# A two-layer conditioned transformer: GpSimd takes the add behind the layer-0 gate, ScalarE three of four widening copies

## The chip, the cores and the metric

The kernel runs on one core of a Trainium2 chip. The metric is the device time of one execution in microseconds (us). Three runs of the kernel before took 860.12, 857.47 and 862.53; their median is 860.12.

## The reference, cut to what matters

64 sequences of 64 tokens, 256 wide, go through two transformer blocks, all in fp32. Each block has 16 heads of 16, attention within a sequence, and an MLP of 1024. Block 0 scales, shifts and gates by a condition vector per sequence; block 1 only scales and shifts.

```python
# block 0 (causal)
mod = jax.nn.silu(condition) @ Wada + bada
sh_a, sc_a, gt_a, sh_m, sc_m, gt_m = jnp.split(mod, 6, axis=1)
xm = _layernorm(x, g1, be1) * (1.0 + sc_a[:, None, :]) + sh_a[:, None, :]
x = x + gt_a[:, None, :] * _attention(xm, Wqkv, Wproj, bproj)
xm = _layernorm(x, g2, be2) * (1.0 + sc_m[:, None, :]) + sh_m[:, None, :]
h = jax.nn.gelu(xm @ W1 + b1, approximate=False)
x = x + gt_m[:, None, :] * (h @ W2 + b2)
# block 1 (padding mask)
normed = _adaln(x, cond, w_adaln1, b_adaln1)
scores = jnp.einsum('blhd,bmhd->bhlm', q, k) / scale
attn = jax.nn.softmax(jnp.where(key_padding_mask[:, None, None, :], -jnp.inf, scores), axis=-1)
x = x + jnp.einsum('bhlm,bmhd->blhd', attn, v).reshape(B, L, D) @ wo.T + bo
normed = _adaln(x, cond, w_adaln2, b_adaln2)
x = x + jax.nn.gelu(normed @ w1.T + b1, approximate=False) @ w2.T + b2
```

## The kernel before, in words

The 64 sequences are cut into 8 blocks of 8 sequences, that is 512 tokens in 4 tiles of 128 rows. A step n does the attention of block n % 8 in layer n // 8 and, interleaved with it, the MLP of the block of step n - 1. So there are 17 steps: step 0 has no MLP, step 16 has no attention, steps 1 to 8 have an MLP of layer 0, steps 9 to 16 one of layer 1. The orders of all engines are written out by hand; each engine runs its own list, and semaphores join them. Large products are made of three passes over high and rest parts of the operands (fp32r), which is why every operand has a `_hi` and a `_lo` tile.

Within a step the 8 sequences go through attention in 4 couples, g = 0 to 3. For each of the 8 score banks VectorE subtracts row maxima (`shift`, lines 756 and 759), ScalarE takes exps (980), TensorE transposes the probabilities (433), ScalarE copies them out (985), TensorE multiplies with the values (461). The division by the row sums goes beside it: VectorE adds the sums (764) and takes reciprocals of a couple, `recip`, 128 x 16 (769); each is written 16 times, once for each value of its head, into `wide`, 128 x 256 (772); TensorE transposes `wide` (`spread_recips`, 448), ScalarE copies the result to `spread` (990), and VectorE multiplies it into the attention numerator, `attnT` (778). `recip` and `wide` have one buffer each. TensorE projects `attnT` (468); VectorE multiplies the gate (784, layer 0), adds the residual (791) and takes statistics for the next norm (648).

The MLP's down product goes tile by tile into two banks in turn (`down`, 513); tile 2 may begin when VectorE has read tile 0. For layer 0 VectorE multiplies a tile by the gate into `gated_m`, which has two buffers (797), and adds it into the residual `x_attn` in place (803); in layer 1 it adds straight from the bank (803 too). What is added to (`res_m_ready`) GpSimd has prepared: residual plus gate times bias (1150 and 1152). The finished tile (`mlp_out`) is stored by SyncE, to DRAM between the layers in layer 0, and its buffer is used again two steps later.

Also within a step, the norm of the next block is made: statistics on VectorE (648 to 659, `ve_a`), the power -1/2 on GpSimd (`rstd_a`, 1133), `xn` on VectorE (665, four tiles), transposes on TensorE (349, first three tiles, then the fourth), scale and shift on VectorE (676 and 682), high part on ScalarE (1020), rest part on VectorE (`xm_lo`, 696). TensorE's q and k products of the next step (363) need these. The same chain for the MLP's norm (`ve_m`, `rstd_m`) ends a step.

GpSimd's list in a step is: half of the attention's residual tiles; the rest parts of the MLP's hidden tiles (1170); two MLP and two attention residual tiles; two more MLP tiles; in step 7 the rest part of layer 1's q, k, v weights (1158); `rstd_a` in two parts; in step 8 the rest part of layer 1's first MLP weights (1158); `rstd_m` in two parts. ScalarE's list behind the gelus is, for g = 2 and 3: the two probability copies of the couple, for g = 2 two exps, the copy to `spread`, for g = 2 two more exps.

Of the kernel before, what the change touches and what calls it, by code (L numbers as in the profile page):

```python
# [80 lines left out]
def build(nc, a, out):  # L81
    with ExitStack() as ctx:
# [560 lines left out]
        def _(dve):  # L643
# [122 lines left out]
            def recips(n, g):  # L766
                wait(dve, sums_done, 2 * (NT * n + g + 1))
                wait(dve, wide_ready, NT * n + g)
                dve.reciprocal(recip[:, :], sums[:, g % 2, :, :, :].rearrange("p x u e -> p (x u e)")).then_inc(recip_ready, 1)
                wait(dve, recip_ready, NT * n + g + 1)  # L770
                wait(dve, spread_done, NT * n + g)
                dve.tensor_copy(wide[:, :, :], recip[:, :].unsqueeze(2).to_broadcast([P, H, HD])).then_inc(wide_ready, 1)
# [20 lines left out]
            def add_down(m, l, b, t, banks=bank_l):  # L793
                wait(dve, down_done, NT * m + t + 1)
                if l == 0:
                    wait(dve, gate_m_loaded, 32 * (b + 1))
                    dve.tensor_tensor(gated_m[:, t % 2, :], banks[t % 2][:, 0:D], gate_m[:, t, :], ALU.mult).then_inc(down_gated, 1)  # L797
                    wait(dve, down_gated, NT * b + t + 1)
                    src = gated_m[:, t % 2, :]
                else:  # L800
                    src = banks[t % 2][:, 0:D]
                wait(dve, res_m_ready, NT * m + t + 1)
                dve.tensor_tensor(x_attn[m % 2][:, t, :], src, x_attn[m % 2][:, t, :], ALU.add).then_inc(mlp_out, 1)
# [152 lines left out]
        def _(act):  # L956
# [29 lines left out]

            def read_spread(n, t):
# [59 lines left out]
            def step(st):  # L1047
# [54 lines left out]
                for g in range(2, BS // 2):  # L1102
                    read_probsT(n, 2 * g - 2)
                    read_probsT(n, 2 * g - 1)
                    if g == 2:
                        exps(n, 4)
# [8 lines left out]
                    if n == NB and g == 2:  # L1115
                        act.wait_ge(up_done, MC * NB)
                        weights_hi(stage_w1[1], w1, w1_loaded[1], w1_hi[1])
                read_probsT(n, 6)
# [9 lines left out]
        def _(pool):  # L1128
# [12 lines left out]
            def residual(i, l, b, kind, tiles=range(NT)):  # L1141
# [6 lines left out]
                for t in tiles:  # L1148
# [3 lines left out]
                    pool.tensor_tensor(x[:, t, :], x[:, t, :], gate_bias[:, t % 2, :] if l == 0 else bias, ALU.add).then_inc(ready, 1)  # L1152

# [28 lines left out]
            def step(st):  # L1182
# [22 lines left out]
                residual(n, l, b, "a", (2, 3))  # L1205
                if st.mlp:
                    residual(*st.mlp, "m", (2, 3))
                if n == NB - 1:
                    weights_rest(stage_wqkv[1], wqkv, wqkv_hi[1], wqkv_lo[1])
                if st.nxt and n > 0:  # L1210
                    for part in range(2):
                        rstd_attn(n + 1, part)
                if n == NB:
                    weights_rest(stage_w1[1], w1, w1_hi[1], w1_lo[1])
                for part in range(2):
                    rstd_mlp(n, part)

# [58 lines left out]
```

## Time and profile before

The page is of one profiled execution. It took 859.45 us, 857.4 of it the span from the first instruction to the last.

| What | Value |
|---|---|
| Profiled execution | 859.45 us |
| Span | 857.4 us |
| Mean granted TensorE clock | 0.992 |
| TensorE (PE) busy | 822.5 us, 96% |
| VectorE (DVE) busy | 703.0 us, 82% |
| ScalarE (ACT) busy | 500.9 us, 58% |
| GpSimd (POOL) busy | 375.8 us, 44% |
| Chain that ended last | PE 68%, DVE 17%, issue 6%, ACT 6%, POOL 1% |

Busy is the time in which an engine had an instruction under way. The chain is followed back from the last instruction: at each step to what released it, or to the instruction before it on its engine. In a timeline, the bracket at the end of a row is the engine's idle time before it and what ended that.

### The profile page before, as it was taken

The page shows a single profiled execution, that of the slowest core. Times are in us where ns is not written, and L with a number is a line of the kernel's source. Part 1 is how long each engine was busy: PE and PEld are TensorE (multiplying, and loading weights), DVE is VectorE, ACT ScalarE, POOL GpSimd, SP SyncE. Part 2 cuts the span into 40 slices and gives each one's busy share as a digit, 9 for nine tenths or more (in the row PEclk, how much of TensorE's full clock was granted, in tenths as well). Part 3 has the DMA queues.
Part 4 walks back from the last instruction along what each step waited for, and adds up shares of the span by engine and source line. Part 5 has one row for each costly group of instructions (what it writes and reads, how often), then busy time and mean ns, then how long its engine had stood idle before and what let it go on. Part 6 is the DMA issues. An engine that isn't in the chain of part 4 may idle for free.

```text
span 857.4 us, 20026 instructions
## 1 busy us (share of the span) xinstructions
PE 822.5 (96%) x7572; PEld 708.2 (83%) x7572; DVE 703.0 (82%) x1670; ACT 500.9 (58%) x916; POOL 375.8 (44%) x402
## 2 busy tenths in 40 slices
PE   8869999999999999999998999999999999999998
PEld 7757888888888888888787878898888879898887
DVE  7777898888989899898988877888888888888750
ACT  4525838375483846648475484756648484765833
POOL 3602816437272553817437181432616153251624
PEclk9989999999999999999999999999999999999999
DMA  9401021030302103030120301001010100100000
GB/s 316 114 1 50 2 71 67 2 99 2 99 2 49 52 2 99 2 99 2 59 70 1 103 1 36 19 2 53 2 54 2 53 2 2 53 2 26 2 26 25
DMA packets 32975, 36.87 MB, mean 43 GB/s; under 512 B 2224, under 2 KB 30640, under 8 KB 32880
## 3 DMA queue, kind: packets, MB, share of 16 engines
q1 hardware_dynamic: 32880, 35.60, 14.0%
q8 instruction: 60, 0.98, 0.5%
q14 instruction: 35, 0.29, 0.1%
HBM read 27.08 MB, written 8.52 MB: 42 GB/s over the span
## 4 chain that ended last, share of the span: by engine, by line
PE 68%; DVE 17%; issue 6%; ACT 6%; POOL 1%; DMA 1%; DVEq 0%; POOLq 0%; SPq 0%; ACTq 0%
PE bank_l L513 16%; PE bank_l L363 8%; PE bank_t L363 7%; PE bank_s L363 5%; PE bank_o L468 5%; PE bank_s L420 5%; PE bank_t L433 4%; PE bank_o L461 4%; PE bank_o L363 4%; DVE sums L764 3%; ACT hid_full L1000 2%; PE bank_o L448 2%; DVE row_max L756 2%; PE bank_l L493 2%; PE bank_s L349 2%
## 5 line engine op out<-in xcount | busy, mean ns | idle before, releaser
L1170 POOL TENSOR_TENSOR hid_lo<-hid_full,hid_hi 128x512 fp32r<-128x512 f32 x128 | 162.7, 1302 | 78.3 <-ACT hid_hi L1012 78.3
L513 PE MATMUL bank_l<-w_hi,hid_hi 128*128 128x256 f32 x480 | 143.4, 299 | 0.1
L513 PE MATMUL bank_l<-w_lo,hid_hi 128*128 128x256 f32 x480 | 133.7, 279 | 0.0
L513 PE MATMUL bank_l<-w_hi,hid_lo 128*128 128x256 f32 x480 | 133.7, 279 | 0.0
L985 ACT ACTIVATE probsT<-bank_t 128x512 f32<-128x512 f32 x128 | 69.8, 598 | 94.0 <-PE bank_t L433 94.0
L980 ACT ACTIVATE probs<-probs 128x512 f32<-128x512 f32 x128 | 75.5, 628 | 47.4 <-DVE probs L759 47.3
L756 DVE TENSOR_REDUCE row_max<-bank_s 128x8 f32<-128x512 f32 x128 | 87.7, 685 | 10.6 <-PE bank_s L420 9.0
L513 PEld LDWEIGHTS bank_l<-w_hi,hid_hi 128*128 128x128 f32 x480 | 90.8, 189 | 5.1 <-DVE gated_m L797 1.9
L1133 POOL TENSOR_TENSOR rstd_m<-ve_m,half_neg 128x3 f32<-128x3 f32 (+1 forms) x32 | 23.3, 728 | 160.4 <-DVE ve_m L659 160.4
L759 DVE TENSOR_TENSOR probs<-bank_s,row_max 128x512 f32<-128x512 f32 x128 | 88.5, 691 | 4.4
L513 PEld LDWEIGHTS bank_l<-w_lo,hid_hi 128*128 128x128 f32 x480 | 91.2, 190 | 0.0
L513 PEld LDWEIGHTS bank_l<-w_hi,hid_lo 128*128 128x128 f32 x480 | 90.8, 189 | 0.0
L764 DVE TENSOR_REDUCE sums<-probs 128x8 f32<-128x512 f32 x128 | 81.2, 676 | 0.5
L990 ACT ACTIVATE spread<-bank_o 128x256 f32<-128x256 f32 x64 | 24.7, 386 | 93.2 <-PE bank_o L448 91.6
L1012 ACT ACTIVATE hid_hi<-hid_full 128x512 fp32r<-128x512 f32 x128 | 77.8, 633 | 1.2
L468 PE MATMUL bank_o<-wproj,attnT 128*128 128x256 f32 x256 | 69.3, 394 | 8.3 <-DVE attnT L778 8.3
L778 DVE TENSOR_TENSOR attnT<-bank_o,spread 128x256 f32<-128x256 f32 x64 | 27.2, 424 | 60.0 <-ACT spread L990 59.6
L420 PEld LDWEIGHTS bank_s<-kpar,qsel 64*128 64x128 f32 x1024 | 67.8, 189 | 1.7
L1000 ACT ACTIVATE hid_full<-bank_l,cols 128x512 f32<-128x512 f32 x96 | 64.8, 691 | 7.4 <-PE bank_l L363 4.3
L433 PE MATMUL bank_t<-ident,probs 128*128 128x128 f32 x512 | 69.0, 279 | 0.0
L420 PE MATMUL bank_s<-kpar,qsel 64*128 64x128 f32 x1024 | 67.5, 272 | 0.0
L433 PEld LDWEIGHTS bank_t<-ident,probs 128*128 128x128 f32 x512 | 59.6, 144 | 5.6 <-issue 0.4
(154 smaller groups left out, 2024.1 us busy)
## 6 DMA issues: line engine op xcount, KB each, us to landing
x_in<-in_x SPq DMA_DIRECT2D x8, 512.0 KB, 6.6
gate_a<-gate_table SPq DMA_DIRECT2D x16, 256.0 KB, 4.2
gate_m<-gate_table SPq DMA_DIRECT2D x16, 256.0 KB, 5.2
between_layers<-x_attn SPq DMA_DIRECT2D x8, 512.0 KB, 5.8
x_in<-between_layers SPq DMA_DIRECT2D x8, 512.0 KB, 5.1
out<-x_attn SPq DMA_DIRECT2D x7, 512.0 KB, 3.2
stage<-in_w SPq DMA_DIRECT2D x2, 1024.0 KB, 10.9
early<-in_wada SPq DMA_DIRECT2D x1, 1024.0 KB, 8.0
```

The costliest lines, as they stand in the source:

```text
L363: mm = pe.matmul(out_, lhs(k, w, x), rhs(k, w, x), start=(i == 0), stop=(i == len(passes) - 1))
L420: mm = pe.matmul(bank_s[u][:, at:at + P].rearrange("p (e k) -> p e k", e=2), qsel[r, j, s, :, :].rearrange("p a q -> p (a q)"), kpar[r, j, ...
L433: mm = pe.transpose(bank_t[x % 2][:, i * P:(i + 1) * P], probs_of(n, x)[:, i * P:(i + 1) * P], ident[:, :])
L468: mm = pe.matmul(bank_o[0][:, 0:D], attnT[:, k, t * P:(t + 1) * P], wproj[l][:, k, :], start=(k == 0), stop=(k == KT - 1))
L513: mm = pe.matmul(bank[:, 0:D], hid[x][:, c, t * P:(t + 1) * P], w2[w][:, c, :], start=(c == x == w == 0), stop=(c == MC - 1 and x == 1))
L756: dve.tensor_reduce(row_max[:, x % 2, :], src, AX.X, ALU.max).then_inc(max_done, 1)
L759: dve.tensor_tensor(at, src, row_max[:, x % 2, :].unsqueeze(2).to_broadcast([P, H // 2, S]), ALU.subtract).then_inc(shifted, 1)
L764: dve.tensor_reduce(sums[:, g % 2, :, x % 2, :], probs_of(n, x).rearrange("p (x e k) -> p x e k", e=2, k=S), AX.X, ALU.add).then_inc(sums_ ...
L980: act.activation(probs_of(n, s), probs_of(n, s), ACT.Exp, scale=SCALE).then_inc(probs_ready, 1)
L1000: act.activation(hid_full[:, c % 4, :], up_bank(c)[:, :], ACT.Gelu, bias=col(f"b1_{l}", c)).then_inc(gelu_done, 1)
L1012: act.activation(hid[0][:, c, :], hid_full[:, c % 4, :], ACT.Copy).then_inc(hid_hi_done, 1)
L1170: pool.tensor_tensor(hid[1][:, c, :], hid_full[:, c % 4, :], hid[0][:, c, :].bitcast(F32), ALU.subtract).then_inc(hid_lo_done, 1)
```

## The change

Two pieces of VectorE's work move. In layer 0, VectorE still multiplies the gate, but GpSimd adds the product to the residual (`add_gated`), one tile at each of four places in its list: before `rstd_a`, behind it, before `rstd_m`, behind it. VectorE's multiplication of tile t now waits until the add of tile t - 2 has freed its `gated_m` buffer, by way of `mlp_out`. And for couples 1 to 3 ScalarE makes `wide` (`widen`): couple 1 behind the probability copies of its own couple and before the exps of bank 4, couples 2 and 3 before the probability copies of their own couple. Couple 0 stays on VectorE. VectorE still takes all reciprocals.

```diff
--- before.py
+++ after.py
@@ -767,8 +767,10 @@
                 wait(dve, sums_done, 2 * (NT * n + g + 1))
                 wait(dve, wide_ready, NT * n + g)
                 dve.reciprocal(recip[:, :], sums[:, g % 2, :, :, :].rearrange("p x u e -> p (x u e)")).then_inc(recip_ready, 1)
-                wait(dve, recip_ready, NT * n + g + 1)
-                wait(dve, spread_done, NT * n + g)
+                if g > 0:
+                    return
+                wait(dve, recip_ready, NT * n + 1)
+                wait(dve, spread_done, NT * n)
                 dve.tensor_copy(wide[:, :, :], recip[:, :].unsqueeze(2).to_broadcast([P, H, HD])).then_inc(wide_ready, 1)
 
             def divide(n, t):
@@ -794,13 +796,13 @@
                 wait(dve, down_done, NT * m + t + 1)
                 if l == 0:
                     wait(dve, gate_m_loaded, 32 * (b + 1))
+                    wait(dve, mlp_out, NT * m + max(t - 1, 0))
                     dve.tensor_tensor(gated_m[:, t % 2, :], banks[t % 2][:, 0:D], gate_m[:, t, :], ALU.mult).then_inc(down_gated, 1)
-                    wait(dve, down_gated, NT * b + t + 1)
-                    src = gated_m[:, t % 2, :]
-                else:
-                    src = banks[t % 2][:, 0:D]
+                    return
                 wait(dve, res_m_ready, NT * m + t + 1)
-                dve.tensor_tensor(x_attn[m % 2][:, t, :], src, x_attn[m % 2][:, t, :], ALU.add).then_inc(mlp_out, 1)
+                if m == NB and t == 0:
+                    wait(dve, mlp_out, NT * NB)
+                dve.tensor_tensor(x_attn[m % 2][:, t, :], banks[t % 2][:, 0:D], x_attn[m % 2][:, t, :], ALU.add).then_inc(mlp_out, 1)
 
 
             dve.wait_ge(setup_exp, 1)
@@ -984,6 +986,11 @@
                 wait(act, pv_done, NT * n + s // 2)
                 act.activation(probsT[:, s % 2, :], bank_t[s % 2][:, :], ACT.Copy).then_inc(probsT_ready, 1)
 
+            def widen(n, g):
+                wait(act, recip_ready, NT * n + g + 1)
+                wait(act, spread_done, NT * n + g)
+                act.activation(wide[:, :, :], recip[:, :].unsqueeze(2).to_broadcast([P, H, HD]), ACT.Copy).then_inc(wide_ready, 1)
+
             def read_spread(n, t):
                 wait(act, spread_done, NT * n + t + 1)
                 wait(act, attnT_ready, NT * n + t)
@@ -1100,9 +1107,12 @@
                     exps(n, 2)
                     exps(n, 3)
                 for g in range(2, BS // 2):
+                    if g == 3:
+                        widen(n, 2)
                     read_probsT(n, 2 * g - 2)
                     read_probsT(n, 2 * g - 1)
                     if g == 2:
+                        widen(n, 1)
                         exps(n, 4)
                         exps(n, 5)
                     read_spread(n, g - 1)
@@ -1115,6 +1125,7 @@
                     if n == NB and g == 2:
                         act.wait_ge(up_done, MC * NB)
                         weights_hi(stage_w1[1], w1, w1_loaded[1], w1_hi[1])
+                widen(n, 3)
                 read_probsT(n, 6)
                 read_probsT(n, 7)
                 read_spread(n, 3)
@@ -1151,6 +1162,12 @@
                         wait(pool, gated, NT * b + t + 1)
                     pool.tensor_tensor(x[:, t, :], x[:, t, :], gate_bias[:, t % 2, :] if l == 0 else bias, ALU.add).then_inc(ready, 1)
 
+            def add_gated(m, t):
+
+                wait(pool, down_gated, NT * m + t + 1)
+                wait(pool, res_m_ready, NT * m + t + 1)
+                pool.tensor_tensor(x_attn[m % 2][:, t, :], gated_m[:, t % 2, :], x_attn[m % 2][:, t, :], ALU.add).then_inc(mlp_out, 1)
+
             def weights_rest(stages, w, hi, lo):
 
                 for k in range(KT):
@@ -1203,17 +1220,26 @@
                         hidden_rest(m, c)
                     residual(*st.mlp, "m", (0, 1))
                 residual(n, l, b, "a", (2, 3))
+                mlp_l0 = st.mlp and lm == 0
                 if st.mlp:
                     residual(*st.mlp, "m", (2, 3))
+                if mlp_l0:
+                    add_gated(m, 0)
                 if n == NB - 1:
                     weights_rest(stage_wqkv[1], wqkv, wqkv_hi[1], wqkv_lo[1])
                 if st.nxt and n > 0:
                     for part in range(2):
                         rstd_attn(n + 1, part)
+                if mlp_l0:
+                    add_gated(m, 1)
                 if n == NB:
                     weights_rest(stage_w1[1], w1, w1_hi[1], w1_lo[1])
+                if mlp_l0:
+                    add_gated(m, 2)
                 for part in range(2):
                     rstd_mlp(n, part)
+                if mlp_l0:
+                    add_gated(m, 3)
 
             schedule(step)
```

## Rows read from the trace of the kernel before

**Rows 1.** A layer-0 and a layer-1 step, between first q products: busy by engine

```profile
220.02:270.43 50.41, 49.63 (x466) 42.52 (x465) 44.50 (x107) 30.22 (x56) 24.79 (x28) 1.00 0.15 43
628.10:677.31 49.21, 49.04 (x467) 42.52 (x465) 41.94 (x100) 30.66 (x56) 18.57 (x20) 1.00 0.08 24
```

**Rows 2.** The waits, whole span: us in total, times, longest

```profile
PE bank_o L468 <- DVE attnT L778: 8.3, 10, 1.9
...
PE bank_s L349 <- DVE xn L665: 6.2, 8, 4.3
...
PEld bank_l L513 <- DVE gated_m L797: 1.9, 8, 0.3
PEld bank_l L513 <- DVE x_attn L803: 1.3, 7, 0.2
```

**Rows 3.** Timeline of VectorE in step 4: start, duration, instruction

```profile
203.33 0.42 DVE L772 COPY wide<-recip 128x256 f32<-128x256 f32 x1
...
207.25 0.34 DVE L772 COPY wide<-recip 128x256 f32<-128x256 f32 x1
207.50 0.41 DVE L797 TENSOR_TENSOR gated_m<-bank_l,gate_m 128x256 f32<-128x256 f32 x1
207.95 0.50 DVE L803 TENSOR_TENSOR x_attn<-gated_m,x_attn 128x256 f32<-128x256 f32 x1
208.38 0.41 DVE L784 TENSOR_TENSOR gated_a<-bank_o,gate_a 128x256 f32<-128x256 f32 x1
...
211.98 0.42 DVE L778 TENSOR_TENSOR attnT<-bank_o,spread 128x256 f32<-128x256 f32 x1
...
212.81 0.42 DVE L797 TENSOR_TENSOR gated_m<-bank_l,gate_m 128x256 f32<-128x256 f32 x1
...
213.60 1.38 DVE L665 TENSOR_SCALAR xn<-x_in,mv_a,rstd_a 128x256 f32<-128x256 f32 x4
```

**Rows 4.** Timeline of ScalarE in the same step

```profile
203.06 1.15 ACT L980 ACTIVATE probs<-probs 128x512 f32<-128x512 f32 x2
204.89 0.39 ACT L990 ACTIVATE spread<-bank_o 128x256 f32<-128x256 f32 x1 [0.68 <-PE bank_o L448]
...
210.61 0.39 ACT L990 ACTIVATE spread<-bank_o 128x256 f32<-128x256 f32 x1 [1.96 <-PE bank_o L448]
```

**Rows 5.** Timeline of TensorE in the same step

```profile
211.67 0.28 PE L513 MATMUL bank_l<-w_hi,hid_lo 128*128 128x256 f32 x1
212.46 1.13 PE L468 MATMUL bank_o<-wproj,attnT 128*128 128x256 f32 x4 [0.51 <-DVE attnT L778]
...
214.71 1.09 PE L349 MATMUL bank_s<-ident,xn 128*128 128x128 f32 x8 [0.25 <-DVE xn L665]
```

**Rows 6.** Timeline of GpSimd in step 4

```profile
208.25 0.81 POOL L1152 TENSOR_TENSOR x_attn<-x_attn,gate_bias 128x256 f32<-128x256 f32 x1
211.82 1.48 POOL L1133 TENSOR_TENSOR rstd_a<-ve_a,half_neg 128x3 f32<-128x3 f32 x2 [2.77 <-DVE ve_a L659]
```

**Rows 7.** Timelines of GpSimd and VectorE in step 8

```profile
466.18 4.96 POOL L1158 TENSOR_TENSOR w_lo<-stage,w_hi 128x1024 fp32r<-128x1024 f32 x2
...
466.50 5.43 DVE L665 TENSOR_SCALAR xn<-x_in,mv_a,rstd_a 128x256 f32<-128x256 f32 x4
```

**Rows 8.** Timelines of GpSimd and VectorE in step 7

```profile
410.72 3.80 POOL L1158 TENSOR_TENSOR wqkv_lo<-stage,wqkv_hi 128x768 fp32r<-128x768 f32 x2
...
413.29 1.25 DVE L659 TENSOR_SCALAR ve_a<-mv_a 128x3 f32<-128x3 f32 x1
```

**Rows 9.** Groups of ScalarE by shape: busy us, mean ns, idle before

```profile
L1020 ACT ACTIVATE xm_hi<-tmp_mod 128x512 fp32r<-128x512 f32 x64 | 37.0, 623 | 15.3 <-DVE tmp_mod L682 11.4 <-PE bank_t L363 3.9
...
L990 ACT ACTIVATE spread<-bank_o 128x256 f32<-128x256 f32 x64 | 24.7, 386 | 93.2 <-PE bank_o L448 91.6
```

**Rows 10.** Timelines of VectorE and ScalarE in step 0

```profile
50.86 0.29 DVE L772 COPY wide<-recip 128x256 f32<-128x256 f32 x1
...
51.69 0.38 ACT L990 ACTIVATE spread<-bank_o 128x256 f32<-128x256 f32 x1 [2.36 <-PE bank_o L448]
```

## Prediction

> **What bounds the kernel now.** I read the busy times first, then the chain of work that ended last, then the waits of TensorE, and last the timelines of one step on each engine. TensorE is busy nearly all the time, so an edit to other engines can only give back what TensorE waits for them. A step in the middle of layer 0 takes 50.41 us, one in the middle of layer 1 takes 49.21 us with the same matmuls [rows 1]. The difference, 1.20 us, is time that layer 0 loses and layer 1 does not. The waits say where [rows 2]: TensorE stands before the projection for VectorE's attnT, before the transposes of the next block for VectorE's xn, and (weight loads) before the third down tile for VectorE's read of the first one, 1.9 / 8 = 0.24 us a step in layer 0 and 1.3 / 7 = 0.19 us in layer 1. So VectorE could give back at most 1.20 + 0.19 = 1.39 us in a layer-0 step and 0.19 in a layer-1 step. The chain agrees: from about 205 to 215 us in step 4 it runs along VectorE, and elsewhere along TensorE.
>
> **What leaves VectorE, in step 4.** Start at couple 2 [rows 3]. Its wide copy begins at 207.25 and gated_m at 207.50, so the copy costs 0.25 us of VectorE's order. From gated_m (207.50) to gated_a (208.38) are 0.88 us, because the add of 0.50 us lies between; an instruction that does not need the one before starts about 0.34 us after a start like gated_m's 0.41 (its end less 0.07, as 208.38 against the add's end at 208.45). So the add costs 0.88 - 0.34 = 0.54. Everything behind comes 0.25 + 0.54 = 0.79 earlier.
>
> The next attnT (211.98) then starts at 211.19 and ends at 211.61. ScalarE's spread that it reads ends at 210.61 + 0.39 = 211.00 [rows 4], so that is not late next. TensorE's projection started at 212.46, right behind that attnT's old end at 212.40; the matmuls before it ended at 211.67 + 0.28 = 211.95, hence the 0.51 us of waiting in its row [rows 5]. If the weight-load wait of 0.24 goes too, they end at 211.71, when attnT is there: the projection comes 0.75 earlier and waits for nothing.
>
> The copy of couple 3 and the second add go too: gated_m for tile 1 comes at 212.81 - 0.79 - 0.25 = 211.77, and xn at 213.60 - 0.79 - 0.25 - 0.45 = 212.11 (0.45 = the 0.79 from gated_m to xn, less 0.34) [rows 3]. Down tile 1, which that gated_m reads, ends at 211.67 + 0.28 - 0.24 = 211.71: just in time. The reciprocal roots from GpSimd came at 211.82 and took 1.48 for both parts [rows 6]; 0.79 earlier is 211.03 to 212.51, the first part by 211.9. GpSimd is free by then: its residual work ends at 208.25 + 0.81 = 209.06, the first new add runs 209.1 to 209.9.
>
> **What the add brings back.** On GpSimd an add of this shape takes 0.74 to 0.81 us (208.25 in [rows 6]) against 0.50 on VectorE. Nothing but the store to DRAM and the reuse of gated_m waits for it, so its length alone costs nothing; its place does. Two rows show that a VectorE instruction that reads all its tensors from SBUF stands still while a GpSimd instruction of that kind runs: xn took 5.43 us for four tiles beside w_lo, not 1.38 [rows 3, 7], and a 128x3 ve_a took 1.25 [rows 8]. The Trainium skill, page "VectorE: DVE Perf Modes", section "Two Vector instructions with no wait between them", says that such an instruction reads through a second SBUF interface that it shares with GpSimd; this trace agrees, with 5.43 us for four xn tiles that take 1.38 alone.
>
> The second add starts when the roots are done, 212.51, and so falls among the xn tiles (212.11, 212.43, 212.75, 213.07). It goes in behind tile 1 (end 212.84) and holds tile 2, which ends at about 213.65 instead of 213.16. TensorE's transposes need three tiles and start at 213.7, where they started at 214.71: 1.0 earlier. TensorE itself arrives at 214.71 - 0.25 (the wait in that row) - 0.75 = 213.71, so the hold costs nothing, or little, if the modelled ends make the waits too short. The third add falls on xm_lo in the same way, for at most 0.75; VectorE has gained 1.0 there plus 0.45 for the add that it lost, so xm_lo is about as early as TensorE. The fourth falls on the next xn, where TensorE is busy with the first q and k products. The new wait before gated_m (tile 2 on the first add, tile 3 on the second) has all of VectorE's rest of the step behind it, and TensorE behind that; but the first add is done at 209.9, and tile 2's gated_m stands behind the xn tiles, which end at about 214.
>
> I take 1.0 us for each of steps 1 to 6, which is also the sum of the three waits, 0.24 + 0.51 + 0.25 (the bounds: 0.4 if the holds cost all they can, 1.39 if none costs): -6.0.
>
> **ScalarE's copies.** The trace has no such copy on ScalarE. The nearest rows are 0.386 us (128x256 from PSUM) and 0.623 (128x512 from SBUF) [rows 9]; I take 0.39, nearest in size, with 0.29 (what VectorE needs alone [rows 10]) and 0.62 kept as bounds. The copy of couple 1 stands before two exps. VectorE's copy started at 203.33, right after the reciprocal [rows 3]; ScalarE's two exps started at 203.06 and take 1.15 [rows 4]. Now the copy runs 203.33 to 203.72, an instruction that follows starts 0.11 before its end (two exps of 0.63 take 1.15), so the exps run 203.61 to 204.76 and spread could start at 204.65. It waits for TensorE until 204.89 anyway: 0.24 to spare, so the copy may take up to 0.63 before the chain feels it. The order is the same in layer 1. The copies of couples 2 and 3 fall where ScalarE waits for TensorE (1.96 us idle before the spread of couple 2). Cost: nothing. If the cover goes, every step from 1 on loses what is above 0.63.
>
> In step 0 there is no such cover. The reciprocal is ready just before 50.86 [rows 10], and the two exps, done long before, now wait behind the copy: 50.87 + 0.39 - 0.11 + 1.15 - 0.11 = 52.19 for spread, which started at 51.69. TensorE waits for that chain in step 0: +0.5 (+0.4 to +1.0).
>
> **Layer 1.** The add stays on VectorE, only the copy before it goes (0.25), more than the 0.19 that TensorE waits for it. Steps 9 to 15: 7 x 0.19 = -1.3 (bounds 0 and -1.4); nothing else can be won, TensorE has hardly a gap there.
>
> **Steps 7 and 8,** where GpSimd also makes the rest parts of weights. In step 7 the first new add goes before two instructions of 1.9 us [rows 8], so they end at about 413.4 and 415.3, not 412.6 and 414.5. Before, ve_a met the second one only and was held to 414.54. Now it comes at 412.5, is held by the first, and its second part by the second: attnT 0.55 later. The copy and add that are gone behind it give 0.7 back, the hold at xn takes 0.35 to 0.4 again: +0.2 (0 to +0.6). In step 8 xn came at 466.50, just after w_lo began, and two of its tiles were held 2.4 us each [rows 7]. Now it comes 0.45 earlier (only the add; TensorE's down tile bounds gated_m), and the order becomes tile, add, tile, w_lo, tile, w_lo, tile. TensorE gets three tiles at 469.9, not 471.6, but the last at 472.3, and two of eight transposes wait for that: -0.3. If one tile more slips in front, up to -3.5; if none does, +0.4.
>
> **Sum.** The profiled execution took 859.45 us, 857.4 of it span. Changes: +0.5 - 6.0 + 0.2 - 0.3 - 1.3 = -6.9, so 852.55. The median of the runs shown is 860.12, 0.67 above; by it 853.2. I say 852.8, between them.
>
> **Rivals.**
> A. The same with more gain: no add gets between the tiles that count, and step 8 opens up. Steps 1 to 6 give 1.39 each (-8.3), step 8 up to -3.5: +0.5 - 8.3 - 2.5 - 1.3 = -11.6, about 848. For: the add only just reaches xn. Against: in [rows 7] GpSimd won between two tiles.
> B. GpSimd's adds take the place of the waits removed: held at xn for the full 0.75 and late at xm_lo, steps 1 to 6 give 0.4 only: +0.5 - 2.4 + 0.4 + 0.4 - 1.3 = -2.4, 857.
> C. The change doesn't reach the bound: attnT waits for ScalarE's spread in place of VectorE's order. For: VectorE waits for spread more than for anything else. Against: in layer 0 that wait is for couples 0 and 1; at couple 2 spread ends 0.19 before attnT could start. Then only 0.6 a step: +0.5 - 3.6 + 0.2 - 0.3 - 1.3 = -4.5, 855.
> D. Slower: ScalarE's copy reads each reciprocal 16 times and is slow. Above 0.63 us it delays spread, the head of VectorE's chain, in the 15 steps from 1 on, above 0.39 in step 0. It eats all the gain when 15 (c - 0.63) + (c - 0.39) = 6.9, at c = 1.05 us; at 1.6 the loss is 14.6 + 1.2 - 6.9 = 8.9: 868. No ScalarE row of this size is near it.
>
> **Chances.** My forecast (848.5 to 855) 0.58, A 0.12, C 0.10, B 0.15, D 0.05. A difference of 0.5%, 4.3 us, is about what can be told from none. Faster: 0.58 + 0.12 + half of C and some of the edges = 0.75; within 0.5%: half of C, B and edges, 0.21; slower 0.04. The range leaves out the far side of A, and D: 847.5 to 857.5.
>
> **What the new profile shows if this holds.** The period of steps 3 to 6 at 49.2 to 49.6 us, of steps 10 to 14 at 49.0; no wait of the projection for attnT above 0.2 us but in step 0; the weight-load waits for gated_m and x_attn gone; wide on ScalarE at about 0.39; spread of couple 1 in step 0 half a microsecond later; xn in step 4 with one tile lengthened by a GpSimd add; step 7 no shorter than 51.4. It is wrong if ScalarE's copy is over 0.63, if xm_lo becomes what TensorE waits for at the q products by more than 0.3, or if steps 7 and 8 grow by more than 1 us.

## The result, and the profile after

The changed kernel took 851.32, 849.35, 852.49 and 852.48 us; the median is 851.9, and its ratio to the kernel before is 0.9886, with a 95% interval of 0.9838 to 0.9935. Six later runs had a median of 852.72 (ratio 0.9908, 0.9873 to 0.9944). Forecast were 852.8 us and a range of 847.5 to 857.5, with faster by over 0.5% the likeliest. The profiled execution took 851.32 us, 849.4 of it span: 8.1 less than the profiled one of before, where the sum said 6.9. Two lines of its page, busy time by engine and the chain that ended last:

```profile
PE 819.8 (97%) x7572; PEld 707.9 (83%) x7572; DVE 683.2 (80%) x1590; ACT 518.2 (61%) x964; POOL 399.8 (47%) x434
...
PE 74%; DVE 11%; ACT 6%; issue 5%; POOL 3%; DMA 1%; POOLq 0%; SPq 0%; ACTq 0%; DVEq 0%
```

VectorE lost 20 us of busy time and 80 instructions, and its share of the chain fell from 17% to 11%. The same two steps as in [rows 1], from first q product to first q product (columns: length, then PE, PEld, DVE, ACT, POOL busy, granted clock, DMA share and GB/s):

```profile
219.38:268.65 49.27, 49.22 (x466) 42.45 (x465) 43.21 (x100) 31.36 (x59) 27.88 (x33) 1.00 0.16 44
621.08:670.06 48.98, 48.82 (x467) 42.48 (x465) 40.39 (x97) 31.69 (x59) 18.73 (x20) 1.00 0.08 24
```

The layer-0 step went from 50.41 to 49.27 us, the layer-1 step from 49.21 to 48.98. I measured every step of every profile in this way. This table, in us, serves for the whole text; its columns are the runs told below, its last line is the span from the start of step 2 to the end:

```
         before  after  again |  e1    e2    e3    e4    c0    e10   e8    e5    e7    d1    e6
step 0   52.13  54.88  51.97 | 50.99 56.48 53.97 57.76 50.95 54.74 51.32 54.88 51.28 55.48 56.19
step 1   51.30  50.03  49.19 | 49.21 51.05 50.30 50.06 50.16 50.41 49.66 50.06 49.16 51.55 50.19
step 4   50.41  49.27  49.28 | 49.29 50.00 50.39 49.27 50.20 49.43 49.76 49.28 49.27 50.11 49.29
step 7   51.60  51.70  51.71 | 51.71 51.16 51.95 51.72 53.03 53.51 51.53 51.72 49.35 51.83 49.37
step 8   55.62  53.11  53.12 | 53.13 54.94 54.98 53.39 55.62 55.98 56.03 51.60 53.12 55.27 51.65
step 9   51.16  51.12  51.11 | 51.12 50.89 51.18 50.97 51.12 50.87 51.14 50.96 51.11 51.09 50.97
step 12  49.21  48.98  48.98 | 48.99 48.98 49.21 48.99 49.20 48.98 49.20 48.98 48.97 49.12 48.98
step 2+  738.3  728.6  728.6 | 728.7 733.3 737.9 728.9 738.5 733.8 735.2 727.0 726.1 735.8 724.7
```

From step 2 on, the two executions of the changed kernel agree within 0.1 us; steps 0 and 1 vary by several. So the runs' totals tell versions apart to 2 or 3 us, the steps of their traces to 0.05.

What [rows 2] showed is now (us in total, times, longest):

```profile
PEld bank_s L349 <- DVE xn L665: 6.7, 9, 1.9
PEld bank_o L468 <- DVE attnT L780: 5.6, 4, 2.1
PE bank_s L349 <- DVE xn L665: 4.8, 3, 1.7
...
PE bank_o L468 <- DVE attnT L780: 4.4, 4, 1.9
```

The projection waits for attnT 4 times and not 10, the transposes for xn 3 times and not 8, and the two weight-load waits of the down product are gone. Three of the four waits for attnT are in step 0; the fourth, 0.55 us, is in step 7, where the prediction had none above 0.2. VectorE and GpSimd in the stretch of [rows 3] and [rows 6] follow. Those rows and the prediction call it step 4, but by the starts of the q products it lies in step 3, from 169.60 us before and from 170.12 here; steps 3 to 6 differ by 0.03 us at most, so nothing hangs on it.

```profile
207.70 0.36 DVE L800 TENSOR_TENSOR gated_m<-bank_l,gate_m 128x256 f32<-128x256 f32 x1
207.98 0.42 DVE L786 TENSOR_TENSOR gated_a<-bank_o,gate_a 128x256 f32<-128x256 f32 x1
208.43 0.54 DVE L793 TENSOR_TENSOR x_attn<-gated_a,x_in 128x256 f32<-128x256 f32 x1
...
211.61 0.42 DVE L780 TENSOR_TENSOR attnT<-bank_o,spread 128x256 f32<-128x256 f32 x1
...
212.42 1.91 DVE L665 TENSOR_SCALAR xn<-x_in,mv_a,rstd_a 128x256 f32<-128x256 f32 x4
```

```profile
207.95 0.74 POOL L1161 TENSOR_TENSOR gate_bias<-gate_m,rows 128x256 f32<-128x256 f32 x1
208.76 0.80 POOL L1163 TENSOR_TENSOR x_attn<-x_attn,gate_bias 128x256 f32<-128x256 f32 x1
209.52 0.74 POOL L1169 TENSOR_TENSOR x_attn<-gated_m,x_attn 128x256 f32<-128x256 f32 x1
...
212.81 0.73 POOL L1169 TENSOR_TENSOR x_attn<-gated_m,x_attn 128x256 f32<-128x256 f32 x1
```

Here attnT starts 41.5 us into its step, 0.9 earlier than before (0.79 was forecast), and xn 1.7 earlier (1.49). The second add falls among the xn tiles and holds one, so four take 1.91 us, not 1.38. ScalarE's copy, by group (busy us, mean ns, idle before):

```profile
L992 ACT ACTIVATE wide<-recip 128x256 f32<-128x256 f32 x48 | 19.9, 416 | 29.8 <-DVE recip L769 29.8
```

### The profile page after: what moved, and what is told of

Its sections match the earlier page's. It is cut to its first block, busy times and chain, and to the rows that moved or that the text cites. A ratio compares the mean times of both kernels' runs of the same rounds, so it can differ in the third digit from the quotient of the medians.

```text
span 849.4 us, 20026 instructions
## 1 busy us (share of the span) xinstructions
PE 819.8 (97%) x7572; PEld 707.9 (83%) x7572; DVE 683.2 (80%) x1590; ACT 518.2 (61%) x964; POOL 399.8 (47%) x434
## 4 chain that ended last, share of the span: by engine, by line
PE 74%; DVE 11%; ACT 6%; issue 5%; POOL 3%; DMA 1%; POOLq 0%; SPq 0%; ACTq 0%; DVEq 0%
PE bank_l L513 18%; PE bank_l L363 7%; PE bank_t L363 7%; PE bank_o L468 6%; PE bank_t L433 5%; PE bank_s L363 5%; PE bank_s L420 5%; PE bank_o L461 4%; PE bank_o L363 4%; PE bank_o L448 3%; ACT hid_full L1007 2%; DVE row_max L756 2%; PE bank_l L493 2%; POOL hid_lo L1187 2%; PE bank_s L415 2%
```

## The experiments

Every kernel but c0 starts from the changed one.

**Which half gives what: e2 and e3.** In e2 VectorE adds the gated tile again; in e3 VectorE makes all copies again. The edits, shortened:

```diff
 e2: add_down(), layer 0                      e3: recips() and widen()
-    return                                  -    if g > 0: return
+    src = gated_m[:, t % 2, :]              +    (copy to wide for every g)
+    (add on VectorE, none on GpSimd)        +    widen(): return
```

> Only the second half of the change: ScalarE makes the broadcast copies, VectorE still adds the gated tile to the residual in layer 0. Theory (VectorE's order sets each step, each half shortens it by its own share): steps 1 to 6 about 49.8 to 50.0 us (50.43 before, 49.27 with both), steps 10 to 14 at 48.99, step 0 late by 0.5 to 2.7, step 8 near 55; the total 3.0 to 5.0 us below the kernel before. Rival (the step shortens only once both are gone, because one wait takes the other's place): steps 1 to 6 stay at 50.3 or more and the total is within 1.5 us of the kernel before.

> Only the first half: GpSimd adds the gated tile in layer 0, VectorE makes all broadcast copies. Theory (own shares): steps 1 to 6 about 49.4 to 49.7 us, since the adds free more of VectorE's order than the copies; steps 10 to 14 stay at 49.21; step 0 near 52.1; step 8 near 53.1; the total 6.5 to 8.5 us below the kernel before, as good as both halves together. Rival (GpSimd's adds hold VectorE as long as they free it, and the gain came from the copies): steps 1 to 6 at 50.2 or more, the total within 3 us of the kernel before.

e2 had a median of 856.09 us (ratio 0.9932, 0.9904 to 0.996) and 50.00 us a step, as the theory said. e3 had 859.46 (0.9989, 0.9963 to 1.0015) and 50.39 a step: the adds alone give 0.02 us a step, where I expected 0.7 to 1.0. The copies alone give 0.41, both together 1.14. So the halves do not add up, and "own shares" fell. The traces show why. VectorE in e3, then GpSimd:

```profile
209.62 0.99 DVE L791 TENSOR_TENSOR x_attn<-gated_a,x_in 128x256 f32<-128x256 f32 x1
```

```profile
209.59 0.74 POOL L1162 TENSOR_TENSOR x_attn<-x_attn,gate_bias 128x256 f32<-128x256 f32 x1
210.28 0.92 POOL L1168 TENSOR_TENSOR x_attn<-gated_m,x_attn 128x256 f32<-128x256 f32 x1
```

In the kernel before the same add was:

```profile
208.82 0.51 DVE L791 TENSOR_TENSOR x_attn<-gated_a,x_in 128x256 f32<-128x256 f32 x1
```

In e3 it comes 0.47 us earlier in the step, just behind the start of GpSimd's last residual instruction, and takes 0.99 us, not 0.51. So it ends 39.7 us into its step, where it ended before. In e2 it is the add of the gated tile:

```profile
211.17 0.90 DVE L805 TENSOR_TENSOR x_attn<-gated_m,x_attn 128x256 f32<-128x256 f32 x1
```

```profile
211.04 0.74 POOL L1161 TENSOR_TENSOR gate_bias<-gate_m,rows 128x256 f32<-128x256 f32 x1
```

It took 0.50 before [rows 3]. With both halves VectorE's add comes at 208.43 and gets in ahead of GpSimd's last residual instruction, which starts at 208.76 in the rows above: 0.54 us, only 0.12 lost. The prediction had this hold, but looked for it only where the new adds stand.

**Is it the hold? c0, e10 and e8.** Layer 0's residual work for tiles 2 and 3 of the attention moves into an idle stretch of GpSimd, so that its list ends 3 us earlier: alone on the kernel before (c0), on e2 (e10), on e3 (e8). In e8 GpSimd's first add also waits for VectorE's add of projection tile 1.

```diff
-                residual(n, l, b, "a", (0, 1))
+                residual(n, l, b, "a", (0, 1) if l else range(NT))
...
-                residual(n, l, b, "a", (2, 3))
+                if l:
+                    residual(n, l, b, "a", (2, 3))
...
                 if mlp_l0:
+                    wait(pool, attn_out, NT * n + 2)      # e8 only
                     add_gated(m, 0)
```

> The kernel before, and only GpSimd's residual work of layer 0 for the attention tiles 2 and 3 (four instructions of 0.74 us) moved behind that for tiles 0 and 1, into a stretch where GpSimd idles; so the residual work late in the step ends some 3 us earlier. It is the control for the two runs that follow. Theory (a VectorE instruction that reads only SBUF is held while GpSimd runs one): the two adds of VectorE that took 0.50 and 0.51 us there come down to 0.42, steps 1 to 6 from 50.43 to about 50.25 us, the total 1 us less. Rival (the place of GpSimd's work is nothing to VectorE): 50.43, no change.

> The copies on ScalarE, the adds on VectorE (as in the run of the copies alone, with 50.00 us a step), and GpSimd's residual work moved as in the control. Theory (alone, the copies gave little because VectorE's add, come 0.41 us earlier, was held 0.89 us by GpSimd's residual work): that add takes 0.42 us, TensorE's wait for attnT of 0.76 us goes down to about 0.25, steps 1 to 6 take 49.45 to 49.6 us. Rival (the copies alone are worth 0.43 us a step, wherever GpSimd's work stands): 49.8 us or more, that is 0.2 us less by the control's own effect at most.

> The adds on GpSimd, the copies on VectorE (as in the run of the adds alone, with 50.38 us a step), GpSimd's residual work moved as in the control, and GpSimd's first add of a step waits until VectorE has added the projection's tile 1, so that GpSimd is idle there. Theory (alone, the adds gave nothing because VectorE's next add, come 0.45 us earlier, was held 0.99 us by GpSimd's residual work): that add takes 0.42 us, TensorE's wait for attnT of 0.46 us goes, steps 1 to 6 take 49.7 to 49.9 us. Rival (the adds give nothing because GpSimd's second add holds VectorE's normalized tiles): 50.2 us or more.

c0 took 50.20 us a step, e10 49.43, e8 49.76: each in, or within 0.05 of, what the hold predicts, none near the rival. In step 3 the same two adds, in e10 and in e8:

```profile
208.43 0.42 DVE L805 TENSOR_TENSOR x_attn<-gated_m,x_attn 128x256 f32<-128x256 f32 x1
```

```profile
205.52 0.42 DVE L791 TENSOR_TENSOR x_attn<-gated_a,x_in 128x256 f32<-128x256 f32 x1
```

So without the hold the copies alone are worth 50.20 - 49.43 = 0.77 us a step and not 0.41, the adds alone 50.20 - 49.76 = 0.44 and not 0.02. Both halves together with the residual work moved were not run. The Trainium skill, page "SBUF — State Buffer", section "SBUF: two separate sides", calls the port pair that VectorE and GpSimd share an exclusive lock for a whole instruction and not a split of bandwidth; these rows agree, 0.99 us against 0.42. The Trainium skill, page "Perfetto Trace Analysis", section "Optimizing Scalar/DVE Operations", warns for that reason that moving work between the two might not help; e3 agrees (0.02 us a step), e8 shows what has to be arranged for it to help.

In their totals these three gain less than that: 859.78 (c0), 855.0 (e10) and 854.03 us (e8). Steps 7 and 8 took part of it back. In c0's step 7 the weights' rest part starts at 404.57, ahead of the copy to `wide` and the add of the gated tile, which take 1.84 and 1.60 us beside it; step 7 grew from 51.60 to 53.03.

**Step 8: e4 and e5.** In e4 the second add stands behind the weights, in e5 the weights ahead of the roots. The edits, shortened:

```diff
 e4                                            e5
-    add_gated(m, 1)                          +    weights_rest(stage_w1[1], ...)
     weights_rest(stage_w1[1], ...)                rstd_attn(n + 1, 0), (n + 1, 1)
+    add_gated(m, 1)                               add_gated(m, 1)
                                              -    weights_rest(stage_w1[1], ...)
```

> The changed kernel, but in step 8 the last add of the gated tile stands behind the rounding of the 2 weight tiles on GpSimd, not ahead of it. Theory (the add slips in between the four normalized tiles, so the weight instructions, 4.7 us each for two, get their turn one tile later, and TensorE waits twice for under 1.7 us and keeps a granted clock of 1.00, not once for 4.3 us with the clock falling to 0.57 behind it): step 8 goes from 53.11 back to 54.6 to 55.6, the total is 1.5 to 2.5 us above the changed kernel. Rival (only the earlier start of the normalized tiles counts, since VectorE's order is shorter): step 8 stays between 52.8 and 53.5 and the total within 0.7 us.

> The changed kernel, but in step 8 GpSimd rounds the 2 weight tiles ahead of the reciprocal roots that VectorE's normalized tiles wait for, not behind them. Theory (the weight instructions hold two of the four normalized tiles for 2.4 us each, which costs TensorE 3.47 us of waits): now the roots come some 4 us later, the tiles are not held, TensorE waits once, for 1.2 to 1.8 us; step 8 takes 51.0 to 51.7 us, not 53.11, and the total is 1.4 to 2.1 us below the changed kernel. Rival (the roots come so late, behind both weight instructions and a held variance instruction, that the wait is the same): 52.8 us or more.

e4: 851.62 us, step 8 at 53.39. My theory, that the slipped-in add saves the step, fell; the rival holds. The transposes before the products, in the changed kernel and in e4:

```profile
464.98 0.88 PE L349 MATMUL bank_s<-ident,xn 128*128 128x128 f32 x6 [1.67 <-DVE xn L665]
467.34 0.44 PE L349 MATMUL bank_s<-ident,xn 128*128 128x128 f32 x2 [1.48 <-DVE xn L665]
```

```profile
469.70 1.09 PE L349 MATMUL bank_s<-ident,xn 128*128 128x128 f32 x8 [3.58 <-DVE xn L665]
```

Two waits or one, they cost about the same. What differs from before is the granted clock (third number from the end) in the 4 us behind the wait, here before and then in e4:

```profile
472.00:474.00 2.00, 2.00 (x14) 2.00 (x13) 1.97 (x5) 0.00 (x0) 0.00 (x0) 0.62 0.04 8
474.00:476.00 2.00, 2.00 (x35) 1.77 (x38) 1.45 (x3) 0.00 (x0) 0.00 (x0) 0.52 0.00 0
```

```profile
470.00:472.00 2.00, 2.00 (x20) 1.97 (x18) 1.97 (x5) 0.00 (x0) 0.00 (x0) 1.00 0.03 8
472.00:474.00 2.00, 2.00 (x46) 1.81 (x45) 1.91 (x5) 0.84 (x3) 0.00 (x0) 1.00 0.00 0
```

0.52 is TensorE at little more than its lower level, 1.2 GHz, and 1.00 is 2.4 GHz. Over the profiles, step 8 splits by that clock. The waits are gaps from one start to the next, above what the same pair takes elsewhere; e1, e7 and the second execution of the changed kernel are like "after", e6 is like e5:

```
          waits for xn   lowest clock behind   step 8   step 8 less the waits
before        4.47            0.52              55.62          51.15
c0            4.46            0.50              55.62          51.16
e2            3.91            0.50              54.94          51.03
e3         2.22 + 1.64        0.50              54.98          51.12
d1         1.83 + 1.64        0.50              55.27          51.80
e8         2.21 + 1.64        0.50              56.03          52.18
e10           3.87            0.50              55.98          52.11
e4            3.75            1.00              53.39          49.64
after      1.83 + 1.64        1.00              53.11          49.64
e5            2.02            1.00              51.60          49.58
```

So of the 2.51 us, 1.0 is shorter waiting and 1.5 the clock that did not fall. In e8 and e10 it was low for longer, at 0.50 to 0.59 in three slices of 2 us, and the rest of the step took 52.1 to 52.2. The length of these waits does not decide alone whether the clock falls: d1, told below, has the same two waits as the changed kernel, and there it fell. In d1 TensorE had also waited 0.73 us longer than in the changed kernel, for probsT, some 4 us before; with it, its 51.80 is 49.64 + 0.73 + 1.4. What decides stays open.

e5: median 848.83 us (ratio 0.985, 0.9823 to 0.9877), step 8 at 51.60, as the theory said, with a wait of 1.85 us. GpSimd, VectorE and TensorE:

```profile
458.03 4.71 POOL L1175 TENSOR_TENSOR w_lo<-stage,w_hi 128x1024 fp32r<-128x1024 f32 x2
462.70 1.41 POOL L1144 TENSOR_TENSOR rstd_a<-ve_a,half_neg 128x3 f32<-128x3 f32 x2
```

```profile
463.66 1.91 DVE L665 TENSOR_SCALAR xn<-x_in,mv_a,rstd_a 128x256 f32<-128x256 f32 x4 [2.02 <-POOL rstd_a L1144]
```

```profile
465.30 1.09 PE L349 MATMUL bank_s<-ident,xn 128*128 128x128 f32 x8 [1.85 <-DVE xn L665]
```

The tiles start 2.1 us later in the step than in the changed kernel and end 1.8 sooner, because nothing but the add holds them.

**Step 7: e7.** The weights are made where ScalarE and GpSimd idle, early in the step.

```diff
                 values(n, 3)
+                if n == NB - 1:
+                    act.wait_ge(v_done, NT * NB)
+                    weights_hi(stage_wqkv[1], wqkv, wqkv_loaded[1], wqkv_hi[1])
...
                 residual(n, l, b, "a", (0, 1))
+                if n == NB - 1:
+                    weights_rest(stage_wqkv[1], wqkv, wqkv_hi[1], wqkv_lo[1])
...                                      (and both taken out of their old places)
```

> The changed kernel, but in step 7 the 2 weight tiles of the next layer are rounded earlier: on ScalarE behind the last values copy (it idles there for 2 us), on GpSimd behind the residual work for tiles 0 and 1 (it idles there for 3.4 us), not late in the step ahead of the reciprocal roots. Theory (in step 7 the roots stand behind the weight instructions, so the normalized tiles come 1.6 us late, and attnT is late by a held variance instruction): both of TensorE's waits, 0.71 and 1.77 us, go; step 7 takes 49.3 to 50.0 us, not 51.70; the total is 1.7 to 2.4 us below the changed kernel. Rival (GpSimd then starts the rest parts of the hidden layer late and TensorE waits for these): 51 us or more.

845.13 us (ratio 0.983, 0.9793 to 0.9867), step 7 at 49.35: both waits are gone. More than the expected 1.7 to 2.4 us in the median came by the start of the runs; from step 2 on it is 728.6 - 726.1 = 2.5. What was there before, GpSimd, VectorE and TensorE in step 7 of the changed kernel:

```profile
407.30 3.60 POOL L1175 TENSOR_TENSOR wqkv_lo<-stage,wqkv_hi 128x768 fp32r<-128x768 f32 x2
410.86 1.42 POOL L1144 TENSOR_TENSOR rstd_a<-ve_a,half_neg 128x3 f32<-128x3 f32 x2
```

```profile
408.29 0.88 DVE L659 TENSOR_SCALAR ve_a<-mv_a 128x3 f32<-128x3 f32 x1
409.29 0.15 DVE L659 TENSOR_SCALAR ve_a<-mv_a 128x1 f32<-128x1 f32 x1
...
411.82 1.91 DVE L665 TENSOR_SCALAR xn<-x_in,mv_a,rstd_a 128x256 f32<-128x256 f32 x4 [1.59 <-POOL rstd_a L1144]
```

```profile
409.85 1.13 PE L468 MATMUL bank_o<-wproj,attnT 128*128 128x256 f32 x4 [0.55 <-DVE attnT L780]
413.47 1.09 PE L349 MATMUL bank_s<-ident,xn 128*128 128x128 f32 x8 [1.61 <-DVE xn L665]
```

The 128x3 ve_a was held, the 128x1 ve_a right behind it was not, though a weight instruction ran beside it; the roots stood behind the weights on GpSimd, and xn waited 1.59 us for them.

**Step 0: e1 and the changed kernel again.** In e1 VectorE makes all four copies in step 0.

```diff
-                if g > 0:
+                if g > 0 and n > 0:
                     return
...
             def widen(n, g):
+                if n == 0:
+                    return
```

> The changed kernel, but in step 0 VectorE makes all four broadcast copies again; everything else stays. Theory (the copy on ScalarE pushes the exps behind it, the spread of couple 1 comes late, and TensorE runs step 0 at a lower granted clock for it): step 0 goes from 54.88 us back to between 52.1 and 53.2, steps 1 to 6 stay at 49.3 each, the total is 1.5 to 2.7 us below that of the changed kernel (about 849.2 to 850.4 on its median of 851.9). Rival (the 2.75 us of step 0 is one execution's clock and has nothing to do with the copies): step 0 stays between 54 and 55.5, the total stays within 1 us.

> The changed kernel once more, beside the one with the three edits and with more rounds. It shows how far its steps repeat from one execution to the next. Theory (only the steps 0 and 1 vary, by TensorE's granted clock): steps 2 to 15 within 0.03 us of the first profile, the start of step 1 anywhere between 64 and 74 us, the median within 1.5 us of 851.9. Rival (the 2.75 us of step 0 come from the change): step 0 again at 54.5 us or more.

e1's step 0 took 50.99 us, below what either its theory or its rival had, and its median was 851.29, 0.6 below the changed kernel's. The changed kernel itself, again, took 51.97 in step 0 and not 54.88. With the copies on VectorE step 0 took 52.13, 50.99, 53.97, 50.95, 51.32 and 56.19; with one copy each on ScalarE 54.88, 51.97, 56.48, 57.76, 54.74, 54.88 and 51.28. After the first ten profiles the two groups did not overlap, and I would have blamed the copies; the last ones mixed them. The same stretch of step 0, first and second execution of the changed kernel:

```profile
60.00:64.00 4.00, 3.07 (x9) 2.20 (x10) 0.96 (x3) 0.80 (x2) 0.00 (x0) 0.50 0.01 2
```

```profile
60.00:64.00 4.00, 3.07 (x38) 2.59 (x27) 1.82 (x5) 1.67 (x4) 0.00 (x0) 1.00 0.01 2
```

The same code got a clock of 0.50 once and 1.00 the other time, with 9 and 38 matmuls recorded as starting in it. So the greater part of the 2.75 us is mere variation, as e1's rival had it. What the copies cost shows in step 0 when it is counted from VectorE's reciprocal of couple 1. From its start to the start of `spread` are 1.65 us in all seven profiles with one copy each on ScalarE, where two exps stand between the copy and `spread`. With the copies on VectorE it is 1.11, or 1.36 in e8 and e6, where the two transposes of `wide` take longer. From the same reciprocal to the end of step 0, in e7 (ScalarE) and then e8 (VectorE):

```profile
51.30:66.71 15.41, 10.11 (x107) 7.79 (x107) 10.09 (x22) 7.87 (x16) 0.00 (x0) 0.78 0.01 2
```

```profile
52.25:67.39 15.14, 10.10 (x106) 7.78 (x107) 10.96 (x25) 5.70 (x11) 0.00 (x0) 0.78 0.01 2
```

The granted clock is 0.78 in both. The second execution of the changed kernel has 15.41 at 0.78 too. At 0.60 it is 18.92, 18.92 and 18.93 with ScalarE (after, e4, e5) and 18.74 with VectorE (e6). So at one clock the copies cost step 0 some 0.2 to 0.3 us.

**How much room the copy has: d1.** Two more copies ahead of each copy, into a tile of their own.

```diff
             def widen(n, g):
...
+                for k in range(2):
+                    act.activation(spare[:, k, :, :], recip[:, :].unsqueeze(2).to_broadcast([P, H, HD]), ACT.Copy)
                 act.activation(wide[:, :, :], recip[:, :].unsqueeze(2).to_broadcast([P, H, HD]), ACT.Copy).then_inc(wide_ready, 1)
```

> The changed kernel, with two more copies of the same size on ScalarE ahead of each of its copies, into a tile that nobody reads: 1.04 us where one took 0.42. It measures how much room the copy has. The prediction's rule (only the copy of couple 1 counts, and only what is above 0.63 us): 0.4 us a step in the 15 steps from 1 on, 6 to 7 us in all. Theory after reading the trace of the changed kernel (the copy of couple 2 stands right ahead of two probsT copies that TensorE's next product needs, with 0.2 us to spare, so its length counts on top): 0.8 to 1.0 us a step in both layers, 12 to 15 us in all. Rival (ScalarE waits for TensorE at every such place, the copies are hidden): no change.

857.12 us, 4 to 5 above the changed kernel; step 4 took 0.84 us more, step 12 only 0.14. From step 2 on it is 7.2 us, 2.2 of them in step 8, where the clock fell. In layer 0 my theory had the size, but for a wrong reason. VectorE and GpSimd in step 4 of d1:

```profile
261.28 0.99 DVE L794 TENSOR_TENSOR x_attn<-gated_a,x_in 128x256 f32<-128x256 f32 x1
...
264.93 0.42 DVE L781 TENSOR_TENSOR attnT<-bank_o,spread 128x256 f32<-128x256 f32 x1
```

```profile
261.26 0.74 POOL L1166 TENSOR_TENSOR x_attn<-x_attn,gate_bias 128x256 f32<-128x256 f32 x1
261.95 0.92 POOL L1172 TENSOR_TENSOR x_attn<-gated_m,x_attn 128x256 f32<-128x256 f32 x1
```

The copy of couple 1 makes VectorE's next reciprocal 0.40 us late (37.81 us into the step, 37.41 in the changed kernel), just what the prediction's rule says for 1.04 us. That lateness moves VectorE's add back behind the start of GpSimd's last residual instruction: 0.99 us, as in e3, and not the 0.56 of step 4 in the changed kernel. The two, 0.40 and 0.43, are what makes attnT late (42.35, 41.52). The copy of couple 2, which I had blamed, makes the two probsT copies late:

```profile
260.67 0.72 ACT L994 ACTIVATE spare<-recip 128x256 f32<-128x256 f32 x2 [0.93 <-DVE recip L770]
261.30 0.40 ACT L995 ACTIVATE wide<-recip 128x256 f32<-128x256 f32 x1
261.60 1.06 ACT L988 ACTIVATE probsT<-bank_t 128x512 f32<-128x512 f32 x2
```

They end at 262.66, and TensorE's product with the values comes 0.41 us later in the step for it; but TensorE waits for attnT afterwards anyway. In layer 1, where no hold comes, probsT ends 0.70 us later (39.84 and 39.14 us into the step) and the product starts 0.13 later (39.89 and 39.76). So the copy of couple 2 has some 0.57 us of cover. VectorE's next reciprocal comes only 0.11 us later there (37.55 and 37.44), so in layer 1 the copy of couple 1 has 0.93 us of cover and not 0.63. Which of the two makes the 0.14 us of step 12 is not separated.

**Together: e6,** that is e1, e5 and e7.

> The changed kernel with three edits together: step 8's weights ahead of the roots (alone 51.6 us, not 53.11), step 7's weights early, and step 0's copies on VectorE. Theory (each edit keeps its own gain): step 7 at 49.3 to 50.0 us, step 8 at 51.6, steps 1 to 6 at 49.3; the total 3.3 to 4.0 us below the changed kernel, 847.9 to 848.6 against its median of 851.9, and a ratio of 0.983 to 0.986 to the kernel before. Rival (the start of the run swamps it): the same as the changed kernel within 1.5 us.

846.13 us median (842.73 to 848.66), ratio 0.9841 (0.9805 to 0.9876). Its profile has steps 7 and 8 at 49.37 and 51.65, and 724.7 us from step 2 on, 3.9 below the changed kernel and 13.6 below before: the least of all. That its median is 1.0 above e7's is its start (step 0 took 56.19 in its profile). It beats both kernels: the six runs of the changed kernel beside it took 847.54 to 853.82.

## Why the prediction was right or wrong

- **What bounds it, and steps 1 to 6: right, the term 0.16 too small.** Each of steps 3 to 6 gave 1.14 to 1.17 us; I had taken 1.0, the sum of three idle times. The idle time in a row is shorter than what TensorE loses, since a matmul of 0.28 us is usually followed by the next one 0.12 us after its start. By starts, the projection in [rows 5] comes 212.46 - 211.67 = 0.79 us after the matmul before it, so 0.67 was lost and not 0.51. The bound of 1.39 held.
- **What leaves VectorE: the sum was right, the two terms were not.** I added 0.25 for a copy and 0.54 for an add as if each shifts all that follows. Each alone runs into GpSimd's residual work (e2, e3). That both together pass it is a meeting of two lists, which I had checked only at the new adds. So the sum came right by luck: VectorE's add starts 0.33 us ahead of GpSimd's instruction (208.43 and 208.76); 0.40 us later, as in d1, and the step takes 50.11, a quarter of the gain.
- **Holds at xn and xm_lo: right in place and price.** One xn tile took 0.87 to 0.94 us and not 0.41, and by starts TensorE lost 0.12 us a step to it. In step 4 xm_lo took 1.81 us, not 1.28, beside the third add, and TensorE's weight loads waited 2.9 us for it in all, not 2.1, still 9 times and 0.4 at most. Rival B's price did not come. The rule itself was too wide: not every instruction that reads all from SBUF is held. In e5 the row sums of two banks, read from and written to SBUF, took 1.26 us beside w_lo (at 457.96), as elsewhere. The Trainium skill, page "VectorE: DVE Perf Modes", section "Two Vector instructions with no wait between them", which the prediction draws on, puts it more narrowly: for an instruction with two tensor inputs in SBUF, or one that runs in a two-port mode. The held adds, with two inputs, fit that; which mode xn and the row sums ran in, no run shows.
- **ScalarE's copy: right in size** (0.416 us for the 0.39 taken), and right in its cover for couple 1 in layer 0, 0.63 us (d1); in layer 1 it is 0.93. The cover for couple 2 is 0.57 us and not the 1.96 of idle time ahead of `spread`, which lies behind the product with the values. Rival D's price of 0.41 a step for 1.04 us was 0.84 in layer 0, by the hold, and 0.14 in layer 1.
- **Step 0: the mechanism right, the term too large.** Behind the exps `spread` came 0.29 to 0.54 us later, as written, but at one clock that cost the step 0.2 to 0.3 us and not 0.5. The profile had +2.75, and most of that is the granted clock of one execution.
- **Step 7: the size was right (+0.1 for +0.2) by luck, the mechanism wrong.** I had ve_a's second part held by the second weight instruction. It was not held; the loss came from the roots, queued behind the weights on their own engine. I named what is behind VectorE's instruction, and not what is behind GpSimd's.
- **Step 8: the order of tiles, add and weights came as written, the term was mis-sized,** -2.5 for -0.3. I had the tiles 0.45 us earlier; they came 1.05 earlier in the step (42.56 us into it, not 43.61). The waits went down by 1.0: in e4, where the tiles come as early but TensorE waits once, by 0.7; letting it go after three tiles and again after the fourth gave the other 0.3. And the clock did not fall behind them, 1.5 more. The clock had no term in my sum, though the kernel before shows it at 0.57 from 472 to 476 us.
- **Layer 1: right.** Steps 10 to 14 gave 0.23 each for 0.19. Step 9 gave 0.04: TensorE waits there 1.02 and 0.78 us for ScalarE, which rounds weights (1.03 and 0.77 before). I take it that this used up what VectorE gave; no run separates it.

The sum came out by errors that partly cancel: from step 2 on the gain is 9.7 us, where my terms for these steps make 6.4 (5 of the 6 steps at 1.0, then -0.2 + 0.3 + 1.3); the totals, which vary with the start of a run, don't show it.

## What to carry to other kernels

When an instruction is taken out of an engine's list, follow each later instruction to its new time and ask what the engine that shares its SBUF port is doing then: the same edit was worth 0.02 or 0.44 us a step, by where the other list stood, and a delay of 0.40 cost 0.84. Give a wait of TensorE two prices, the wait and the clock behind it, and read both from rows. And compare versions by the steps of their traces: a start that varies by several microseconds had nearly made a cause of chance.

## What the runs showed of the hardware that was not expected

- A VectorE add of 128x256 took 0.42 us alone and 0.90 to 0.99 beside a GpSimd instruction of 0.74; two that started 0.22 and 0.24 before one ended took 0.50 and 0.51 (0.42 and 0.43 in c0, where GpSimd was idle).
- A 128x3 tensor_scalar was held by a weight instruction (0.88 us for 0.17), a 128x1 one was not (0.15), nor were the row sums (128x8 from 128x512, two in 1.26 us).
- TensorE's clock fell to 0.50 behind 3.85 to 4.47 us of waits for xn in step 8 of six kernels, and stayed at 1.00 behind 2.02, 3.47 and 3.75; in d1 it fell behind 3.47 too. The fall made the rest of the step 1.4 to 1.5 us longer, in two kernels 2.5.
- ScalarE writes each of 128x16 values 16 times in 0.416 us, with 0.31 from one start to the next.
